# One run table for all gather passes, sums in two column sets, node one-hots from spread ids

## The edit

One table `run_rows` with rows of 112 bf16 serves all four passes (`send_runs` is otherwise as before), in place of `run_h` (100) and `run_t` (112). `sum_runs` replaces `job_sum_runs` and `run_sums`: the first two of the three parts are added in one product of 66 columns, the third is added onto the second column set, seven PSUM banks hold both sets, and VectorE adds the sets at the end. In the pass with coordinates, the local node ids are stored once by `source_runs` (`loc_d`), spread to all partitions by a broadcast load for each batch, and compared with the lane number, which gives the transposed one-hot without TensorE transposes and ScalarE copies; the source's part of `t` is reduced straight from the loaded rows. `source_runs` has two `quads` buffers and two PSUM halves. The map of the seven banks (`db`) is made by `sort_map` and loaded here. The blanking of `cell2` moves into `place_cells`, that of `msg2` into `to_cells`. Core of the diff:

```diff
-                blank = ((run_h, zpad[:, 0:HW], TILES_D), (run_t, zpad[:, 0:TW], TILES_D),
-                         (cell2, pad2[:, :, :].rearrange("p u w -> p (u w)"), TC), (msg2, zpad[:, 0:2 * (F2 + 1)], TILES_N))
+                blank = ((run_rows, zpad[:, 0:RUNW], TILES_D),)
...
-            place_cells()
+            place_cells(((cell2, pad2[:, :, :].rearrange("p u w -> p (u w)"), TC),))
...
-            to_cells(h_nm[:, :, :].rearrange("p b f -> p (b f)"), C + 1, F2, cell2, load_weights)
+            to_cells(h_nm[:, :, :].rearrange("p b f -> p (b f)"), C + 1, F2, cell2, load_weights,
+                     ((msg2, zpad[:, 0:2 * (F2 + 1)], TILES_N),))
...
@@ source_runs @@
+                        sp.dma_start(maps["da"][:, :], map_dram["db"][0:TILES_D].rearrange("(a q) -> a q", a=1)).then_inc(s_db, 16)
...
+                        for q in range(8):
+                            tr = nc.tensor.transpose(ps[0:QT, 6 + q // 4, (q % 4) * P:(q % 4 + 1) * P], locs[:, q * QT:(q + 1) * QT], ident[:, :])
...
-                            if ch:
-                                pe.wait_ge(s_took, ch)
+                            if ch >= 2:
+                                pe.wait_ge(s_took, ch - 1)
...
-                            if ch:
-                                act.wait_ge(s_shift, ch)
-                            nc.scalar.copy(quads[:, 0:nb * RUN, :],
+                            if ch >= 2:
+                                act.wait_ge(s_shift, ch - 1)
+                            nc.scalar.copy(quads[:, ch % 2, 0:nb * RUN, :],
...
@@ sum_runs in place of job_sum_runs @@
+                    loc, node_hot = sb_in(c, "loc", [P, R, G * P], BF16), sb_in(c, "node_hot", [P, R, G * P], BF16)
+                    both = sb_in(c, "both", [P, R, G, 2, KD])
+                    s_loc = [sem_in(c, f"loc{n}") for n in range(R)]
+                    s_node, s_pick, s_here, s_there, s_new = (sem_in(c, n) for n in ("node_hot", "picked", "here", "there", "new"))
+
+                def through_zeros(first):
+                    for q in range(ABANKS2):
+                        mm = nc.tensor.matmul(ps[:, q, :], zero[:, 0:P], zero[:, :], start=first, stop=not first)
...
+                                if planes is not None:
+                                    sp.wait_ge(s_there, k + 1)
+                                sp.dma_start(got[:, n, :, :], view[:, ds(t, G), :]).then_inc(s_got[n], 16)
+                                if planes is not None:
+                                    sp.wait_ge(s_node, k + 1)
+                                    sp.dma_start(loc[:, n, :], bcast(loc_d[ds(t * P, G * P)].unsqueeze(0), [P, G * P])).then_inc(s_loc[n], 16)
+
+                    @block.tensor
+                    def _(pe):
+                        pe.wait_ge(s_zero, 1)
+                        through_zeros(True)
+                        nc.tensor.sem_inc(s_sum, R)
+                        if planes is not None:
+                            nc.tensor.sem_inc(s_pick, R)
+                        with pe.Fori(0, NID) as i:
+                            for n in range(R):
+                                k, t = i * R + n, i * STEP + n * G
+                                if planes is not None:
+                                    ids = block_ids(ENG.PE, "d", t, NB - 1)
+                                    pe.wait_ge(s_node, k + 1 + R)
+                                    pe.wait_ge(s_here, k + 1)
+                                    for g in range(G):
+                                        mm = nc.tensor.matmul(ps[:, 7, g * 12:(g + 1) * 12], node_hot[:, n, g * P:(g + 1) * P],
+                                                              flat[:, ds(ids[g] * W + 3 * AW, 12)], start=True, stop=True)
+                                    mm.then_inc(s_pick, 1)
+                                at = block_ids(ENG.PE, "da", t, ABANKS2 * 512 - 2 * AW)
+                                pe.wait_ge(s_got[n], 16 * (i + 1))
+                                pe.wait_ge(s_hot, k + 1)
+                                for g in range(G):
+                                    nc.tensor.matmul(sums[:, ds(at[g], 2 * AW)], oh[:, n, g, :], part[n][:, g, 0:2 * AW], start=False, stop=False)
+                                    mm = nc.tensor.matmul(sums[:, ds(at[g] + AW, AW)], oh[:, n, g, :], part[n][:, g, 2 * AW:3 * AW],
+                                                          start=False, stop=False)
+                                mm.then_inc(s_sum, 1)
+                        pe.wait_ge(s_sum, NID * R + R)
+                        through_zeros(False).then_inc(s_closed, 1)
+
+                    @block.vector
+                    def _(v):
+                        def node(i, n):
+                            k = i * R + n
+                            v.wait_ge(s_loc[n], 16 * (i + 1))
+                            v.wait_ge(s_pick, k + 1)
+                            nc.vector.tensor_scalar(node_hot[:, n, :], loc[:, n, :], lane_c[:, 0:1], None, ALU.is_equal).then_inc(s_node, 1)
+
+                        def coordinates(i, n):
+                            k = i * R + n
+                            v.wait_ge(s_got[n], 16 * (i + 1))
+                            v.wait_ge(s_new, 2 * i + 2)
+                            nc.vector.tensor_reduce(both[:, n, :, 1, :],
+                                                    part[n][:, :, 3 * AW:3 * AW + 12].rearrange("p g (q f) -> p g f q", q=3)[:, :, 0:KD, :],
+                                                    AX.X, ALU.add).then_inc(s_there, 1)
+                            v.wait_ge(s_pick, k + 1 + R)
+                            nc.vector.tensor_reduce(both[:, n, :, 0, :],
+                                                    ps[:, 7, 0:G * 12].rearrange("p (g q f) -> p g f q", g=G, q=3)[:, :, 0:KD, :],
+                                                    AX.X, ALU.add).then_inc(s_here, 1)
+                            if n == R - 1:
+                                new, att = (rd[:, ds(i * STEP, STEP), w:w + KD] for w in (NEWP, ATT))
+                                here, there = (both[:, :, :, q, :].rearrange("p r g f -> p (r g) f") for q in range(2))
+                                v.wait_ge(s_here, k + 2)
+                                nc.vector.tensor_tensor(new, here, att, ALU.add).then_inc(s_new, 1)
+                                v.wait_ge(s_new, 2 * i + 3)
+                                v.wait_ge(s_there, k + 1 + R)
+                                nc.vector.tensor_tensor(new, new, there, ALU.subtract).then_inc(s_new, 1)
+
+                        def turn(i, last):
+                            for n in range(R):
+                                k = i * R + n
+                                v.wait_ge(s_sum, k + 1)
+                                one_hot(oh[:, n, :, :], rd, i * STEP + n * G, LOC).then_inc(s_hot, 1)
+                                if planes is not None:
+                                    if not last or n < R - 1:
+                                        node(i + (n + 1) // R, (n + 1) % R)
+                                    coordinates(i, n)
+
+                        nc.vector.memset(zero[:, :], 0.0).then_inc(s_zero, 1)
+                        if planes is not None:
+                            nc.vector.sem_inc(s_node, R)
+                            nc.vector.sem_inc(s_here, 1)
+                            nc.vector.sem_inc(s_there, R)
+                            nc.vector.sem_inc(s_new, 2)
+                            node(0, 0)
+                        with v.Fori(0, NID - 1) as i:
+                            turn(i, False)
+                        turn(NID - 1, True)
+                        v.wait_ge(s_closed, 1)
+                        for q in range(ABANKS2):
+                            nb = min(PER_BANK2, NB - q * PER_BANK2)
+                            two = ps[:, q, 0:nb * 2 * AW].rearrange("p (b s w) -> p b s w", s=2, w=AW)
+                            to = acc[:, q * PER_BANK2:q * PER_BANK2 + nb, :]
+                            nc.vector.tensor_copy(to, two[:, :, 0, :]).then_inc(s_kept, 1)
+                            v.wait_ge(s_kept, 2 * q + 1)
+                            nc.vector.tensor_tensor(to, to, two[:, :, 1, :], ALU.add).then_inc(s_kept, 1)
+                        v.wait_ge(s_kept, 2 * ABANKS2)
```

More of the change, by code:

```diff
@@ L47 @@
 SSETS = -(-(((E + (RUN - 1) * NB * NB) // RUN + NB * (P - 1)) // P + 1) // 16) * 16
-HW, TW = 100, 112
+RUNW = 112
 assert NT * TURN == TILES_N and NT % 2 == 0
@@ L113, in build @@
         rec_r = dram("rec_r", (P * TILES_N, RW))
-        map_dram = {k: dram(f"map_{k}", (MAPLEN,), I32) for k in ("d", "da", "r", "ra", "s", "c1", "c2")}
+        map_dram = {k: dram(f"map_{k}", (MAPLEN,), I32) for k in ("d", "da", "db", "r", "ra", "s", "c1", "c2")}
         QW = C + 1 + 4
-        run_h = dram("run_h", (P * TILES_D, HW // 2))
-        run_t = dram("run_t", (P * TILES_D, TW // 2))
+        run_rows = dram("run_rows", (P * TILES_D, RUNW // 2))
```

(115 more changed lines are left out.)

53 lines of the change are left out of this document (7 added, 46 removed).

## What the kernel has to compute

```python
edge_index = jnp.stack([src, dst])
h = jnp.maximum(_layernorm(x, axis=-1), 0.0); x = x + _L0_gnn_ref(h, edge_index, edge_attr_3, ...)  # GMM conv
h = jnp.maximum(_layernorm(x, axis=-1), 0.0); x = x + _L1_gnn_ref(h, edge_index, ...)               # 2 SAGE convs, mean
h = jnp.maximum(_layernorm(x, axis=-1), 0.0); x = x + _L2_gnn_ref(h, edge_index, edge_attr_3, ...)  # spline convs
h = jnp.maximum(_layernorm(x, axis=-1), 0.0); x = x + _L3_gnn_ref(h, edge_index, ...)               # 2 SAGE convs, sum

# one SAGE convolution of L1 and L3:
agg = jax.ops.segment_sum(x[src], dst, num_segments=num_nodes)   # gather by source, sum by destination
return agg @ W_l + b + x @ W_r
# L2 moves the edge coordinates before its last convolution (t has 3 numbers for each node):
new_pseudo = jnp.clip(pseudo + t[col] - t[row], 0.0, 1.0)        # row = src, col = dst
```

## The kernel as it stood

| | |
|---|---|
| time, median of 3 | 13818.29 us |
| profiled execution: time, span | 13831.79 us, 13829.8 us |
| mean granted TensorE clock, share of full | 0.568 |
| busy: PE, PEld, DVE, ACT, POOL | 6285.6, 4940.2, 5430.3, 2328.0, 6857.4 us |

### Its profile

How to read it: one execution, slowest core, us unless ns; L and a number is a source line. 1 busy time by engine, 2 the same in 40 slices (tenths; PEclk the granted TensorE clock), 3 DMA queues, 4 the chain that set the end, 5 groups by cost and what they waited for, 6 DMA issues and landing times. The chain is left out here.

```text
span 13829.8 us, 178811 instructions
## 1 busy us (share of the span) xinstructions
PE 6285.6 (45%) x43931; PEld 4940.2 (36%) x43932; DVE 5430.3 (39%) x10147; ACT 2328.0 (17%) x6702; POOL 6857.4 (50%) x6936
## 2 busy tenths in 40 slices
PE   5100455555666554542433536654444444543534
PEld 1100244435666433331312424434444333432423
DVE  8100544444444566651622423451112333442425
ACT  0000133322222111110012032201111111122030
POOL 0777366655666566635025060036666666435060
PEclk8555766665555677765555555575555555555555
DMA  9910111113333111118953342100000111123344
GB/s 343 143 15 4 37 69 68 69 47 89 92 92 92 44 42 42 42 25 84 217 79 124 72 154 47 40 12 12 12 12 14 23 23 24 30 78 121 74 148 75
DMA packets 1426903, 979.04 MB, mean 71 GB/s; under 512 B 1005919, under 2 KB 1279363, under 8 KB 1409099
## 3 DMA queue, kind: packets, MB, share of 16 engines
q1 hardware_dynamic: 915018, 523.31, 16.8%
q10 hardware_dynamic: 265600, 183.22, 6.5%
q0 software_dynamic: 246144, 270.92, 6.4%
HBM read 455.13 MB, written 560.15 MB: 73 GB/s over the span
## 5 line engine op out<-in xcount | busy, mean ns | idle before, releaser
L2506 POOL DMA_INDIRECT msg<-msg,idx x1792 | 1770.1, 988 | 1064.1 <-issue 526.1
L2336 POOL DMA_INDIRECT cell<-rec,idx x944 | 934.2, 990 | 1280.4 <-ACT rec L2324 1014.1
L984 POOL DMA_INDIRECT run_h<-rec,idx x816 | 801.3, 982 | 1406.8 <-ACT rec L968 1174.2
L665 DVE TENSOR_TENSOR oh<-iota_f,rd 128x512 bf16<-128x512 f32 (+1 forms) x1185 | 818.1, 691 | 1573.9 <-DMA maps_c<-map_c 648.3
L2059 POOL DMA_INDIRECT cell<-rec,idx x936 | 978.1, 1045 | 605.2 <-ACT rec L2041 332.8
L1736 POOL DMA_INDIRECT rec_d<-rec,idx x880 | 907.3, 1031 | 681.2 <-ACT rec L1681 434.7
L396 POOL DMA_INDIRECT rec_r<-sc_rec,sc_idx x832 | 861.8, 1036 | 585.8 <-ACT sc_rec L387 306.1
L939 DVE TENSOR_SCALAR hot<-loc,lane_c 128x512 bf16<-128x512 bf16 x1088 | 383.9, 373 | 1235.6 <-DMA b<-in_L_gnn_stn_b 732.0
L2486 PE MATMUL ps<-w_stn,hft 128*128 x1792 | 575.0, 477 | 574.5 <-ACT hft L2440 456.1
L2274 PE MATMUL ps<-h_rows,oht 128*128 x1888 | 451.0, 403 | 721.8 <-ACT oht L2281 552.4
L954 PE MATMUL ps<-planes,hot 128*128 x3264 | 368.7, 281 | 897.9 <-issue 436.4
(11 more groups left out here) (425 smaller groups left out, 14801.3 us busy)
## 6 DMA issues: line engine op xcount, KB each, us to landing
loc<-loc_s SPq DMA_DIRECT2D x136, 1024.0 KB
got<-rec_d SPq DMA_DIRECT2D x234, 416.0 KB
got<-run_h SPq DMA_DIRECT2D x708, 100.0 KB
rec_d<-padd ACTq DMA_DIRECT2D x4, 12480.0 KB
rec_d<-padd ACTq DMA_DIRECT2D x4, 12064.0 KB
cin<-cell SPq DMA_DIRECT2D x224, 136.0 KB
cell<-rec,idx POOLq DMA_INDIRECT x1880
msg<-msg,idx POOLq DMA_INDIRECT x1792
```

Of the source, the lines that this page charges most:

```text
L665: return nc.vector.tensor_tensor(oh, bcast(iota_f[:, :].unsqueeze(1), [P, G, P]), bcast(local.unsqueeze(2), [P, G, P]), ALU.is_equal)
L984: nc.gpsimd.indirect_dma_start(out=out, out_offset=bass.IndirectOffsetOnAxis(ap=idx[:, u, m % HU:m % HU + 1], axis=0), in_=rec[:, m, :], i ...
L2336: nc.gpsimd.indirect_dma_start(out=cells, out_offset=bass.IndirectOffsetOnAxis(ap=idx[:, n, g:g + 1], axis=0), in_=rec[:, n, g, :], in_off ...
L2506: nc.gpsimd.indirect_dma_start(out=msgs, out_offset=bass.IndirectOffsetOnAxis(ap=idx[:, n, g:g + 1], axis=0), in_=msg[:, n, g, :], in_offs ...
```

## On the chip

The kernel now needs 2.4% more time.

The changed kernel took 14157.07 us (median of 8 runs, 14144.69 to 14167.92) against 13817.25 us before: the ratio is 1.0244, 95% interval 1.0233 to 1.0255. It is slower by 340 us; 325 us less had been forecast.

What follows compares the result with a forecast made beforehand. The prediction held that no one engine bounds any of three stretches for its whole length; 45 + 95 + 140 + 45 = 325 us off gave 13490 us, range 13350 to 13610, faster by over 0.2% at 0.94.

Steps and rivals of the forecast that it cites:

- The plain passes: Three sums without coordinates: 12 products per batch become 8, half of them 66 columns wide; 15 us off each, 45 together.
- gap of register loads: Between batches of the plain passes: the time for register loads was taken to stay as it was.
- The pass with coordinates: Sum with coordinates: transposes, half the picks and the `oht` wait go; VectorE limits at about 1.9 us per batch; 140 us off.
- The stages ahead of the sends: Run building and message summing before the first send: 45 and 95 us were to be taken off.
- the run numbering: Building the runs: two `quads` and two PSUM sets overlap TensorE's 56.0 us of waits; 45 us off.
- the message sums: Message stage: pads own the transfer queues and end it; with one table left, sums run at VectorE's pace; 95 us off.
- The wider send rows cost nothing: Sends: the wider rows of the single run table were to add no time.
- the moved pads land in idle queues: Blanking of `cell2` and `msg2`: moved to stages with idle queues; no time of its own in the sum.
- Seven banks to open and close give some back: Plain passes: opening and closing seven PSUM banks returns part of the gain; no separate size given.
- The way in which the time would end on the other side: Whole kernel: slower, at about 13900 us, if three named costs occurred; slower was given chance 0.04.
- the extra address arithmetic lengthened the plain passes: Plain passes: one of three conditions for ending slower at about 13900 us; no size of its own.
- two others that did not occur: Other conditions for about 13900 us: single PSUM bank serializes every coordinate-pass batch; moved pads delay the cell scatters.

## Looking back

### Why the prediction was wrong

The forecast was 13490 us, 325 us faster; the kernel became 340 us slower, 14157.07 us. The main cause: the sums are paced by TensorE's instruction queue, and the change gave that queue four more address instructions (each computes, from a block's id in a register, where in PSUM a product adds) per batch of four tiles. Adding the third part to a second column set means a second register address per tile. With that one address alone taken back (both products of a tile onto the first set, the sums still complete) the plain passes fell from 400 to 280 us and the pass with coordinates from 695 to 574 us. The whole came to 0.9899 of the kernel before, against 1.0244 with the second address. Of 13817.25 us, 0.9899 is 13678 us, still above the forecast range of 13350 to 13610 us: a second step, the pass with coordinates, failed too.

- **The plain passes, forecast 15 us shorter each, were 121 us longer.** This is the step that failed first. The prediction read TensorE's 148.7 us of busy products as its cost, took a third of the products off, and held the "gap of register loads" between batches to be fixed; the new addresses stood at nothing in its sum. The gap did stay (0.48 us before, 0.50 us after), but the burst of products grew from 0.61 to 1.08 us with a third of them gone. Burst and gap belong to one chain in the queue: a load of the block ids (0.33 us), and an address instruction ahead of the first product of each tile. Eight addresses in place of four took a batch from 1.08 to 1.59 us, so an address costs (1.59 - 1.08) / 4 = 0.13 us; 236 batches of 0.51 us more are 120 of the 121 us. The number of products does not enter: eight or twelve products with eight addresses took 400 us, eight or twelve with four took 279 to 284 us. Nor does the change of place from one product to the next: with the loops over parts and tiles exchanged in the kernel before, so that every product adds elsewhere than the one ahead of it while the queue still computes four addresses, a pass took 4 to 5 us more.
- The Trainium skill, Perfetto Trace Analysis, section "Sequencer-only Instruction (DRAIN, etc)", says that the sequencer fetches the next instruction only after it has executed such an instruction, and that the profile shows its execution alone. This trace is in line with it: an address instruction is shown with 37 to 46 ns, and costs 0.13 us.
- **The pass with coordinates, forecast 140 us shorter, was 105 us longer.** The prediction made VectorE the limit, at 1.9 us per batch, because transposes and ScalarE's copies go. They did go, but a batch took 2.94 us, and VectorE waited 359.0 us for TensorE's picks. The queue's chain, it seems, had been the limit before: four addresses for picks, four for sums and two id loads in each batch are twice the chain of a plain pass, and twice 279 us is 558 of the 589.6 us. No run took the addresses of the picks away, so this part is read from counts and not shown. With one address per tile of the sums the changed pass has the same eight addresses and two loads, and took 573.8 us. So all that the change took off TensorE there, with the wait for ScalarE's copies (135.2 us by the profile), was worth some 16 us, where 140 had been forecast; the four more addresses cost 121 us.
- **The stages ahead of the sends, forecast 140 us shorter (45 for the run numbering and 95 for the message sums), were 153.5 us shorter.** The mechanism was right, but the sum came out so near because two misses offset each other. The numbering gave less: from its first copy to its last product it fell from 161.8 to 128.3 us, by 33 us, and it began 8 us later since earlier stages had run longer, so that 25 us were left at its end. The message stage gave more, 128 us. Before, its sums ended at 6938.6 us and the last pad was issued at 6990.7 us, so the pads did hold it, as the prediction read. Putting the two moved pads back made the first send 71 us later; what is left of the 153.5 us, some 57 us, goes with the one run table in place of two by this subtraction, and was not tried by itself. One reading was wrong: of VectorE's 357.1 us ahead of `mid`, the 154.5 us of "issue" are time for which the profile names no releaser, and not the issue of message loads.
- **"The wider send rows cost nothing" and the moved pads land in idle queues: right.** The first send with its 448-column copies took 412.3 us from its first scatter to the sum's first load, against 414.4 us; the cell scatters 1392.8 against 1394.6 us.
- **"Seven banks to open and close give some back": right.** The stretches behind the first, third and fourth sum, in which the banks are closed (and opened for the next), are 10.5, 7.9 and 6.8 us longer.
- The way in which the time would end on the other side held the true cause in half a clause, "the extra address arithmetic lengthened the plain passes", beside two others that did not occur: no wait of TensorE for the single PSUM bank shows in the trace (its 171.9 us ahead of the picks are put down to "issue" and the node one-hots), and the moved pads delayed nothing. Its chance of 0.04 was far too low for a cost that nothing in the rows had bounded.

### What to carry to other kernels

Where an engine is idle on "issue" ahead of every burst, count what its queue executes, not what it multiplies. In this kernel register loads and address instructions set the period, and products behind an address already computed cost next to nothing. Where that holds, merging products pays only if it also takes addresses away, and splitting an accumulation over a second region doubles them. To bound such a cost before a change, read the line's view with its queue instructions, and compare the spacing of products that follow an address instruction with that of those that do not.

### What was unexpected of the hardware

At the 0.50 clock, a product whose address is computed afresh follows the one ahead by 0.12 us whether that one has 33 or 66 columns, while twelve products with four addresses fit in 0.61 us. A burst longer by 0.19 us (with the loops over parts and tiles exchanged in the kernel before) made a pass of 236 batches only 4 to 5 us longer: here the queue's instructions hide the products, and not the other way round.
